# A cross-attention and mixture-of-experts kernel whose block is closed by a barrier of semaphores alone, without GpSimd's drain

**Trace summary.** How to read it: one execution, slowest core, us unless ns; L and a number is a source line. 1 busy time by engine, 2 the same in 40 slices (tenths; PEclk the granted TensorE clock), 3 DMA queues, 4 the chain that set the end, 5 groups by cost and what they waited for, 6 DMA issues and landing times.

```text
span 1228.1 us, 30335 instructions
## 1 busy us (share of the span) xinstructions
PE 1196.7 (97%) x10994; PEld 976.9 (80%) x10995; DVE 652.1 (53%) x1814; ACT 546.2 (44%) x896; POOL 425.4 (35%) x356
## 2 busy tenths in 40 slices
PE   8999999999999999899999999999999999999996
PEld 6667667766777676788888888888888888888995
DVE  3678888888888889744552222222222222222332
ACT  4566666666666665645322222222222222223442
POOL 3211444443434433236455433333332222222332
PEclk9999999999999999999999999999999999999998
DMA  5544565565655443435444433333333333333432
GB/s 157 155 139 139 174 174 174 173 174 174 174 174 174 140 139 106 107 57 96 74 79 79 69 52 52 51 50 51 51 52 51 49 51 51 52 52 40 57 49 30
DMA packets 176432, 121.07 MB, mean 99 GB/s; under 512 B 103840, under 2 KB 159392, under 8 KB 176320
## 3 DMA queue, kind: packets, MB, share of 16 engines
q1 hardware_dynamic: 148832, 81.41, 27.3%
q0 software_dynamic: 26400, 37.09, 17.5%
q10 hardware_dynamic: 1088, 1.05, 0.3%
HBM read 57.24 MB, written 45.46 MB: 84 GB/s over the span
## 4 chain that ended last, share of the span: by engine, by line
PE 92%; DVE 3%; DMA 2%; issue 1%; ACT 0%; SPq 0%; POOL 0%; POOLq 0%; DVEq 0%
PE banks L566 74%; PE banks L595 5%; PE banks L609 5%; PE banks L620 4%; DMA heads<-qT 2%; DVE row_max L1090 1%; PE banks L601 1%; PE banks L572 1%; PE banks L649 1%; DMA out<-x_sb,token 1%; SPq L309 0%; PE banks L749 0%; DVE att_rows L1103 0%; ACT qT L910 0%; PE banks L655 0%
## 5 line engine op out<-in xcount | busy, mean ns | idle before, releaser
L513 POOL DMA_INDIRECT out<-x_sb,token x135 | 210.7, 1561 | 415.0 <-DVE x_sb L1441 351.2
L928 ACT ACTIVATE qT<-banks 128x1024 f32<-128x1024 f32 (+1 forms) x75 | 70.4, 938 | 462.4 <-PE banks L566 434.9
L1435 DVE TENSOR_TENSOR heads<-qT,banks 128x1024 f32<-128x1024 f32 (+1 forms) x75 | 83.6, 1115 | 340.3 <-PE banks L566 337.7
L566 PE MATMUL banks<-down_sb,heads 128*128 x1080 | 245.5, 379 | 0.9 <-DVE heads L1435 0.9
L566 PE MATMUL banks<-xnT,kT 128*128 128x256 f32 (+1 forms) x1216 | 242.8, 357 | 0.6 <-DVE xnT L1320 0.6
L566 PE MATMUL banks<-xnT,probs 128*128 128x256 f32 (+1 forms) x1184 | 238.4, 359 | 0.0
L566 PEld LDWEIGHTS banks<-xnT,kT 128*128 128x128 f32 x1216 | 212.1, 190 | 25.9 <-issue 0.7
L566 PEld LDWEIGHTS banks<-xnT,probs 128*128 128x128 f32 x1184 | 208.4, 190 | 25.1
L566 PEld LDWEIGHTS banks<-down_sb,heads 128*128 128x128 f32 x1080 | 204.0, 190 | 28.2 <-issue 1.1
L462 POOL DMA_INDIRECT sorted_x<-xn,slots_now x128 | 125.3, 979 | 247.3 <-PE banks L620 81.3
L1090 DVE TENSOR_REDUCE row_max<-banks 128x16 f32<-128x2048 f32 x64 | 146.6, 2290 | 30.9 <-PE banks L595 30.4
(11 more groups left out here) (187 smaller groups left out, 1238.7 us busy)
## 6 DMA issues: line engine op xcount, KB each, us to landing
xn<-sorted_x SPq DMA_DIRECT2D x240, 64.0 KB
x_sb<-in_x SPq DMA_DIRECT2D x16, 512.0 KB, 4.1
ctxT_sb<-in_ctx SPq DMA_DIRECT2D x16, 512.0 KB
heads<-kT SPq DMA_DIRECT2D x128, 64.0 KB
heads<-qT SPq DMA_DIRECT2D x128, 64.0 KB
xT_sb<-in_xT SPq DMA_DIRECT2D x16, 512.0 KB, 5.4
out<-x SPq DMA_DIRECT2D x16, 512.0 KB
gate_sb<-_L_ffn_kernel_gating_EDF SPq DMA_DIRECT2D x8, 512.0 KB
```

The source lines that it names most:

```text
L513: pool.indirect_dma_start(out=out[:, :], out_offset=bass.IndirectOffsetOnAxis(ap=token[:, v, h:h + 1], axis=0), in_=ys[:, 2 * u + h, :], i ...
L566: last = nc.tensor.matmul(dst, lhsT, rhs, start=(i == 0), stop=(i == len(pairs) - 1))
L928: nc.scalar.activation(gatedT[:, 0:w * F], all_banks[:, 1024 * place:1024 * place + w * F], ACT.Silu).then_inc(s_silu, 1)
L1435: nc.vector.tensor_tensor(fusedT[:, u, 0:w * F], gatedT[:, 0:w * F], gate_up[:, 1024:1024 + w * F], ALU.mult).then_inc(s_fuse, 1)
```

**Timings so far.**

| | before |
|---|---|
| time, median of 3 runs | 1227.38 us (1226.47 to 1228.01) |
| span of the profiled execution | 1228.1 us |
| TensorE busy | 1196.7 us (97%) |
| VectorE busy | 652.1 us (53%) |
| ScalarE busy | 546.2 us (44%) |
| GpSimd busy | 425.4 us (35%) |
| mean DMA rate | 99 GB/s |

**Reference program.**

```python
def reference(x, ctx_1024, Wq, bq, Wk, bk, Wv, bv, Wo, bo, router, gating, up, down):
    x = x + xattn(layernorm(x), ctx_1024, ctx_1024, ...)   # 16 heads of 16 features, softmax(QK^T / 4) V, Wo
    x = x + ffn(layernorm(x), router, gating, up, down)
    return x

def ffn(x, kernel_router_DE, kernel_gating_EDF, kernel_up_EDF, kernel_down_EFD):
    probs_BTE = jax.nn.softmax(jnp.einsum('BTD,DE->BTE', x, kernel_router_DE), axis=-1)
    weights_BTX, indices_BTX = jax.lax.top_k(probs_BTE, 2)
    norm_weights_BTX = jax.nn.softmax(weights_BTX, axis=-1)
    one_hot_BTXE = jax.nn.one_hot(indices_BTX, num_classes=E)
    full_weights_BTE = jnp.sum(one_hot_BTXE * norm_weights_BTX[..., None], axis=2)
    gating_BTEF = jnp.einsum('BTD,EDF->BTEF', x, kernel_gating_EDF)
    fuse_BTEF = jax.nn.silu(gating_BTEF) * jnp.einsum('BTD,EDF->BTEF', x, kernel_up_EDF)
    down_BTED = jnp.einsum('BTEF,EFD->BTED', fuse_BTEF, kernel_down_EFD)
    return jnp.einsum('BTED,BTE->BTD', down_BTED, full_weights_BTE)
```

**Modification.** The block is opened with `no_gpsimd_drain=True`. At its end the engines other than GpSimd retire with a plain drain, GpSimd doesn't drain its DMA rings, and all meet in a barrier made of semaphores alone. The bodies of the engines, with every wait in them, stay as they are.

```diff
@@ -251,7 +251,7 @@
         PAIR_STEPS = EARLY_STEPS + 29
         TABLE_STEPS = PAIR_STEPS + 18
 
-        block = ctx.enter_context(nc.Block())
+        block = ctx.enter_context(nc.Block(no_gpsimd_drain=True))
 
         def wait(eng, semaphore, value):
```

**Estimate beforehand.** Bound only by its end: the last scatter-adds, then GpSimd's 8.347 us drain, with SyncE 4.3 us in the barrier. Span 1228.1 - (1228.0 - 1223.7) = 1223.8 us; time 1227.38 - 4.2 = 1223.2 us, between 1221.9 and 1225.2 us.

**After the run.** New time over old: 0.9977, so close to no change.

| | before | after |
|---|---|---|
| time, median of 20 runs each | 1228.76 us (1226.15 to 1231.33) | 1225.67 us (1222.09 to 1230.02) |
| mean of the same runs | 1228.60 us | 1225.96 us |
| span of the profiled execution | 1228.1 us | 1223.8 us (its own time: 1225.58 us) |

The ratio is 0.9977, with a 95% interval of 0.9969 to 0.9985: faster, by 0.23% (1.8 to 3.8 us). The forecast was 1223.2 us, from 1221.9 to 1225.2 us; the time lies 0.5 us above that range. The span fell by 4.3 us, as forecast. So the study has two questions: what in the tail gave the 4.3 us, and why the measured times show less.

The account below looks back on a forecast made before the run.

Parts of the forecast that it names:

- the tail, the stretch from SyncE's last branch to the end, gains 4.2 us: Block closing, line 76: without GpSimd's drain SyncE's 4.3 us barrier wait goes; 4.2 counted, as the barrier may be a hop longer.
- nothing is added and nothing upstream moves: Other engines and all work before the closing: the change adds nothing there, as the drain stood behind all work.
- a body that is slower by 1.4 us: All before the tail: theory posed with the experiments, not in the prediction; body 1.4 us slower without the drain; no chance given.
- The rival that the work moves behind the barrier: Program end: GpSimd's software queue needs 1223.7 to 1227.9 us anyway, time stays about 1227.3 us; chance of within 0.2% 0.12.
- from a median of three runs to one time with a narrow range: Whole kernel: 4.2 us taken off the measured median 1227.38 gives 1223.2 us, 0.34% less, between 1221.9 and 1225.2 us.

**Why the prediction was right about the tail and wrong about the time.**

**What made the kernel faster.** The closing of the block had held GpSimd's drain on the path to the end. It ended at 1227.9 us in a span of 1228.1 us, while SyncE had seen the last scatter-add land at 1223.5 us and stood 4.3 us in the barrier. Without the drain that wait is 0.2 us, and the end comes 0.4 us behind SyncE's last branch in place of 4.6 us. That is 4.2 us of the 4.3 us that the span fell by.

**The step that the tail, the stretch from SyncE's last branch to the end, gains 4.2 us: right.** In five profiles of the two kernels, whose bodies lasted from 1220.8 to 1224.1 us, it was 4.6 us in both with the drain, and 0.4 or 0.5 us in all three without. A kernel without the drain, but with a wait of GpSimd for the last scatter-add and 4.1 us of memset in its place, had a tail of 4.2 us and took 1228.46 us beside 1229.35 us for the kernel before (ratio 0.9992, 0.9983 to 1.0001). So the drain costs by its length.

**The step that nothing is added and nothing upstream moves: held, as far as the scatter lets one see.** The instructions in the bodies are the same, and the stage that adds the experts' tiles lasts 686.0 to 686.1 us from its first weighted copy to its last in all eight profiles. For the stage before it many runs have to be compared. On one chip the mean span, less the tail read from a profile of the same kernel, was 1227.5 - 4.6 = 1222.9 us over 28 runs of the kernel before. Over the 17 runs without any drain at the end (6 of the changed kernel, 11 with the memset) it was 1222.8 us. The difference is 0.1 us, give or take 0.8 us (a 95% interval), so a body that is slower by 1.4 us is out there.

**The rival that the work moves behind the barrier: wrong.** Where both are on record, the measured time stood above the span by 1.75 to 1.77 us in the kernel without the drain and by 1.76 to 1.78 us in the kernel with it, in the mean of every sample. The whole shortening of the span is in the time.

**The step that failed: from a median of three runs to one time with a narrow range.** The prediction took its 4.2 us off 1227.38 us, the median of 3 runs. Twenty runs of that kernel, of which these are the first three, had their median at 1228.76 us, so the base was 1.4 us low. Against it the sample of the changed kernel was 3.1 us faster and not 4.2, which makes the other 1.1 us of the miss (1225.67 - 1223.2 = 2.5 us). The range was 3.3 us wide, where single runs of the changed kernel went from 1222.1 to 1230.0 us. The profile had offered a warning: its span was 1228.1 us, above all three times. With the 1.75 us by which a time exceeds its span, which only the later runs showed, that execution took an estimated 1229.9 us, 2.5 us above the median that I used. 4.3 us off 1229.9 is 1225.6 us, but that this meets the measured 1225.67 us is luck: 1229.9 us is one execution too, 1.1 us above the median of 20.

**What the shortfall of the first comparison was.** These are the three comparisons of the same two kernels:

| comparison | runs after, before | ratio | 95% interval | means, us less |
|---|---|---|---|---|
| first | 20, 20 | 0.9977 | 0.9969 to 0.9985 | 2.6 |
| second, another time | 6, 28 | 0.9969 | 0.9957 to 0.9982 | 3.7 |
| third, another chip than the second | 5, 17 | 0.9952 | 0.9939 to 0.9965 | 5.2 (against 29 runs) |

The first and third intervals don't overlap, though the kernels are the same: a sample shifts as a whole by more than the scatter inside it tells. Two samples of the kernel before on one chip gave 0.9996 (0.9987 to 1.0005), and its mean differed by 1.1 us between two chips; that of the changed kernel by 2.8 us. The plain average of the three ratios is 0.9966, which is 4.2 us of 1228; that of the differences of the means is 3.8 us. Both agree with the tail, and speak against a body that is slower for lack of the drain, but they rest on three samples that spread from 2.6 to 5.2 us: a side effect of up to about 1 us in either direction isn't excluded.

In the profiles the scatter arises in the attention stage, ahead of the first tile's weighted copy, which starts from 529.1 to 533.8 us in eight profiles of the same bodies. In six of them that stage has one or two dips: stretches of 3.4 us in which the granted clock is 0.50 (1.2 GHz) while TensorE is at work. Five of the eight dips lie near 490 us. In the profile of the changed kernel in the first comparison the clock is at 0.50 from 422 to 424 us, and the mean of the stretch around it (us, busy of PE, PEld, DVE, ACT, POOL, clock, DMA share, GB/s) is 0.93:

```profile
400.00:425.00 25.00, 23.54 (x333) 16.57 (x328) 19.59 (x57) 14.12 (x29) 9.98 (x9) 0.93 0.52 155
```

The two profiles without such a dip are those of the kernel before, which alone could look like a cost of leaving out the drain. The mean clocks of the runs speak against that. If the kernel before had the clock at 0.50 from its last matmul, at 1217.5 us, to the end, it would lose 10.6 * 0.5 / 1228 = 0.0043, so by this estimate a run without a dip doesn't show less than 0.996. Of its 28 runs on one chip 15 show 0.995 or less, so they lost clock in their bodies too, though no profile shows where.

The scatter goes with the clock in both kernels. Among those 28 runs the mean span was 1225.1 us at a clock of 0.998 (3 runs) and 1227.9 us at 0.995 (13 runs). Among the 20 of the changed kernel in the first comparison it was 1221.9 us at 0.998 (3 runs) and 1228.0 us at 0.994 (2 runs). One dip takes at most 3.4 * 0.5 = 1.7 us of TensorE's work, by estimate. What sets the dips off wasn't isolated.

**What the drain itself is.** The prediction priced the 4.2 us behind the landing and left open what the drain does in them. Put behind the landing, one drain took 6.19 us, and the kernel took 1232.10 us, 2.75 us more than the kernel before beside it, of which the longer tail (6.4 us against 4.6) makes 1.8. A second and third drain right behind it took some 40 ns each. This fits a cost of 6.2 to 6.6 us that begins when GpSimd has written its last descriptors; the kernel before had hidden 2.2 us of it under the last transfer. For this change the exposed part was all that counted, and that was read rightly.

**What to carry to other kernels.**

Price the closing of a block from the row of GpSimd's drain and from the moment at which another engine has seen the last store land: only the stretch between them is gained, and here it was gained in full, 4.2 us, with the waits for all stores in the bodies. Those waits are then all that holds the end: with the drain left out, the barrier was passed 3.7 us before a last memset of GpSimd was done. A drain moved behind a wait for the last landing cost more than the one that overlapped it, by 1.8 us of tail. A gain of 4 us in 1228 us needs many runs in more than one sample, and a forecast of the time itself needs a base of more than three runs; a mean granted clock that includes an idle tail doesn't sort runs into equal bodies.

**What was unexpected in the hardware.**

GpSimd's drain cost 6193 ns with no transfer in flight, the same in two kernels, and 34 to 40 ns when repeated at once; the one before any DMA took 169 ns. The time of an execution stood 1.70 to 1.85 us above its span in all 119 runs that have both on record. The same kernel moved by 1.1 to 2.8 us in its mean between two chips, more than the intervals inside one sample suggest. The granted clock fell to 0.50 for 3.4 us at a time with TensorE busy, in six of eight profiles, five times of eight near 490 us. Without the drain the closing barrier was passed by 1223.3 us while GpSimd's memset ran to 1227.0 us.
